# A normalised linear-attention layer on one core: the small matrix product associated the other way, output stores issued by ScalarE, set-up chunks moved

**Profile.** One profiled execution on the slowest core, in us unless ns is written; L12 is line 12 of the kernel. 1 busy time (PEld: TensorE's weight loads), 2 busy tenths in 40 slices (PEclk: granted clock), 3 DMA queues, 4 the chain that ended last, 5 costly groups with the idle time before them and its releaser, 6 DMA issues.

```text
span 2210.9 us, 62776 instructions
## 1 busy us (share of the span) xinstructions
PE 2153.4 (97%) x25965; PEld 1091.2 (49%) x25965; DVE 1657.6 (75%) x2267; ACT 1654.8 (75%) x2662; POOL 1428.7 (65%) x2066
## 2 busy tenths in 40 slices
PE   5999999999999999999999999999999999999999
PEld 4444445445445555445555455454545455554444
DVE  6999878876888778887788868887687876666620
ACT  5777767777777777777777777777777777777755
POOL 1688966666666666666666666666666666666610
PEclk6999999999999999999999999999999999999999
DMA  9234147754666546665576646676366654344335
GB/s 348 81 106 129 34 154 230 222 190 139 206 217 218 170 141 221 217 219 157 158 222 215 216 134 191 208 228 191 122 204 214 218 187 130 122 133 130 116 144 200
DMA packets 205501, 391.35 MB, mean 177 GB/s; under 512 B 19360, under 2 KB 20640, under 8 KB 205216
## 3 DMA queue, kind: packets, MB, share of 16 engines
q1 hardware_dynamic: 204576, 386.74, 54.8%
q10 hardware_dynamic: 640, 0.59, 0.1%
HBM read 253.04 MB, written 134.22 MB: 175 GB/s over the span
## 4 chain that ended last, share of the span: by engine, by line
PE 80%; DVE 10%; DMA 4%; issue 2%; POOL 2%; ACT 1%; SPq 0%; ACTq 0%; DVEq 0%
PE prod L908 15%; PE prod L910 15%; PE prod L909 15%; PE blend L943 10%; PE blend L945 9%; PE blend L944 9%; PE acc L926 6%; DVE kv L728 3%; DVE sigma L736 2%; DVE stats L676 2%; DMA out<-o_sb 2%; DMA ring<-in_x 1%; DVE sig_kv L742 1%; POOL kv L432 1%; DMA xs<-in_x 1%
## 5 line engine op out<-in xcount | busy, mean ns | idle before, releaser
L728 DVE TENSOR_TENSOR kv<-prod,bias 128x960 f32<-128x960 f32 x512 | 590.5, 1153 | 267.1 <-PE acc L926 145.0
L541 ACT ACTIVATE sq<-kv 128x960 f32<-128x960 f32 x512 | 513.3, 1003 | 334.5 <-DVE kv L728 278.1
L908 PE MATMUL prod<-w_hi,ring 128*128 128x480 f16 x2048 | 750.1, 366 | 13.0 <-POOL ring L416 9.1
L909 PE MATMUL prod<-w_lo,ring 128*128 128x480 f16 x2048 | 749.5, 366 | 1.7 <-issue 1.7
L910 PE MATMUL prod<-w_hi,ring 128*128 128x480 f16 x2048 | 749.5, 366 | 0.5 <-issue 0.5
L736 DVE TENSOR_REDUCE sigma<-sq 128x64 f32<-128x960 f32 x512 | 586.4, 1145 | 139.8 <-ACT sq L541 138.4
L432 POOL TENSOR_TENSOR kv<-kv,sig_kv 128x512 f32<-128x512 f32 x512 | 543.3, 1061 | 101.8 <-DVE sig_kv L742 97.7
L416 POOL TENSOR_TENSOR ring<-xa,ring 128x512 f16<-128x512 f32 x448 | 520.5, 1162 | 3.3 <-ACT ring L535 3.3
L421 POOL TENSOR_TENSOR kv<-sigma,eps_h 128x64 f32<-128x64 f32 x512 | 167.9, 328 | 486.9 <-ACT sigma L547 486.9
L561 ACT ACTIVATE o_sb<-blend,shift,out_scale 128x512 f32<-128x512 f32 x480 | 367.2, 765 | 59.2 <-DMA out<-o_sb 37.6
L526 ACT ACTIVATE xa<-xa,y_shift,y_scale 128x512 f32<-128x512 f32 x448 | 359.5, 803 | 53.2 <-DMA xa<-in_x 52.7
(11 more groups left out here) (136 smaller groups left out, 1087.0 us busy)
## 6 DMA issues: line engine op xcount, KB each, us to landing
out<-o_sb SPq DMA_DIRECT2D x480, 256.0 KB, 3.7
xa<-in_x SPq DMA_DIRECT2D x224, 512.0 KB, 4.6
xs<-in_x SPq DMA_DIRECT2D x416, 256.0 KB, 3.5
ring<-in_x SPq DMA_DIRECT2D x15, 1024.0 KB, 19.2
o_sb<-in_x SPq DMA_DIRECT2D x32, 256.0 KB, 2.7
out<-xs SPq DMA_DIRECT2D x32, 256.0 KB, 2.0
ring<-in_x SPq DMA_DIRECT2D x2, 512.0 KB, 18.2
ring<-in_L_conv_w_qkv SPq DMA_DIRECT2D x1, 768.0 KB
```

Of the source, the lines that this page charges most:

```text
L541: nc.scalar.activation(sq[:, :].rearrange("p (t h j) -> p t h j", t=GT, j=J), kv[:, s % KVS, :, :, 0:J], ACT.Square).then_inc(squared, 1)
L728: dve.tensor_tensor(kv[:, s % KVS, :, :, 0:J], prod[:, 2 * (s % 2):2 * (s % 2) + 2, 0:KV].rearrange("p t (h j) -> p t h j", j=J), bias[:, ...
L908: pe.matmul(o, hi, w_hi[:, a, :], start=a == 0, stop=False)
L909: pe.matmul(o, hi, w_lo[:, a, :], start=False, stop=False)
```

**Timings so far.**

| | before |
|---|---|
| time, median of 3 | 2210.76 us |
| the profiled execution | 2212.66 us, span 2210.9 us |
| TensorE busy | 2153.4 us, 97% |
| VectorE busy | 1657.6 us, 75% |
| ScalarE busy | 1654.8 us, 75% |
| GpSimd busy | 1428.7 us, 65% |
| ScalarE squares (L541) | 512 of 1003 ns, idle before them 334.5 us |
| ScalarE evacuations (L561) | 480 recorded of 765 ns, idle 59.2 us, 37.6 us of it for the store of the same buffer |
| ScalarE normalising (L526) | 448 of 803 ns, idle 53.2 us, 52.7 us of it for the load |
| stores (L353, SyncE) | 480 recorded of 256 KB, 3.7 us from issue to landing |

**Task.**

```python
def layer(x, w_qkv, b_qkv, kln_w, kln_b, vln_w, vln_b):
    y = group_norm(x, groups=32, eps=1e-5)                  # per image
    qkv = einsum('bchw,oc->bhwo', y, w_qkv) + b_qkv         # o = 768
    q, k, v = split(qkv.reshape(b, n, 16, 48), 3, axis=-1)  # 16 heads of 16
    k = layernorm(k, kln_w, kln_b)     # over the 16 of a head, std with ddof=1
    v = layernorm(v, vln_w, vln_b)
    kv = einsum('bnhd,bnhe->bhde', k, v) / n
    out = einsum('bnhd,bhde->bnhe', q, kv)
    return x + to_nchw(out)
```

**Patch.** The sums of k and v, S, are now accumulated transposed, and the small product is associated the other way: instead of U = S G (257 columns, copied to SBUF by ScalarE) and then U times L, TensorE makes T = S L, where L is kept in a packed form of 32 columns; VectorE spreads T over the diagonal blocks, and G times T follows. The factor per row that TensorE used to spread is now turned by a VectorE transpose. Output stores are issued by ScalarE, each after a wait for its own evacuation, and mostly after the rounding of a later step. ScalarE takes 14 set-up chunks instead of 15, the last two of slot 14 instead of slots 12 and 13; VectorE combines their sums after its last own chunks. At the last step of the projections the evacuations and stores stand around the squares.

```diff
--- before.py
+++ after.py
@@ -49,8 +49,8 @@
 MEAN = AGGR + 4
 FOLD = 8
 
-BY_ACT = [(4, 1), (5, 1), (6, 1), (7, 1), (8, 0), (8, 1), (9, 0), (9, 1), (10, 0), (10, 1), (11, 0), (11, 1), (12, 1),
-          (13, 0), (13, 1)]
+BY_ACT = [(4, 1), (5, 1), (6, 1), (7, 1), (8, 0), (8, 1), (9, 0), (9, 1), (10, 0), (10, 1), (11, 0), (11, 1), (14, 0),
+          (14, 1)]
 EARLY = 12
 
 OWN = 2 * EARLY - sum(i < EARLY for i, _ in BY_ACT)
...
@@ -106,10 +106,10 @@
         tab = sb("tab", [P, C_KEPT], fp32)
         ident = sb("ident", [P, P], fp32)
         g_mat = sb("g_mat", [P, 2, C + 1], fp32)
-        l_mat = sb("l_mat", [P, 2, P], fp32)
-        l_sc = sb("l_sc", [P, 2, P], fp32)
+        l_mat = sb("l_mat", [P, 2, PACK], fp32)
+        l_sc = sb("l_sc", [P, 2, PACK], fp32)
         s_mat = sb("s_mat", [P, 2, P], fp32)
-        u_mat = sb("u_mat", [P, 2, C + 1], fp32)
+        t_mat = sb("t_mat", [P, 2, P], fp32)
         m_hi = sb("m_hi", [P, 2, HALVES, P], fp16)
         m_lo = sb("m_lo", [P, 2, HALVES, P], fp16)
         stats = sb("stats", [P, HALVES, N // UNIT, 6], fp32)
...
@@ -168,14 +169,15 @@
         early = spare[:, 648:652].rearrange("p (a n) -> p a n", a=HALVES)
         junk = kv[:, 3, :, :, :].rearrange("p a h j -> p (a h j)").rearrange("p (i t) -> p i t", i=2)
         first_y = kv[:, 4, :, :, :].rearrange("p a h j -> p (a h j)")[:, 0:HALVES * STEP].rearrange("p (a t) -> p a t", a=HALVES)
-        l_mat2 = kv[:, 1, :, :, :].rearrange("p a h j -> p (a h j)")[:, 0:2 * P].rearrange("p (g c) -> p g c", g=2)
+        l_full, l_full2 = (kv[:, 1, :, :, :].rearrange("p a h j -> p (a h j)")[:, i * 2 * P:(i + 1) * 2 * P]
+                           .rearrange("p (g c) -> p g c", g=2) for i in range(2))
 
         prod = ctx.enter_context(nc.psum_tensor("prod", [P, 4, 512], fp32))
         blend = ctx.enter_context(nc.psum_tensor("blend", [P, 2, 512], fp32))
         acc = ctx.enter_context(nc.psum_tensor("acc", [P, 512], fp32))
         small = ctx.enter_context(nc.psum_tensor("small", [P, 512], fp32))
 
-        u_out = [small[:, 0:C + 1], acc[:, 2 * PACK:2 * PACK + C + 1]]
+        t_out = acc[:, 2 * PACK:4 * PACK].rearrange("p (g c) -> p g c", g=2)
         shift_out = acc[:, 512 - HALVES:512]
 
         hel = tab2[0:PAIR, C_HEL - C_KEPT:C_HEL - C_KEPT + 60].rearrange("p (v x) -> p v x", v=2)
...
@@ -346,12 +346,6 @@
                 if before >= 0:
                     sp.wait_ge(stats_done, 2 * IUNITS + before + 1)
                 sp.dma_start(chunk_at(n), x_v[b, :, c % 2, c // 2 * UNIT:(c // 2 + 1) * UNIT]).then_inc(xs_in[i], 16)
-
-            def store(k):
-                b, u, half = k // ISTEPS, k % ISTEPS // 2, k % 2
-                sp.wait_ge(evacuated, k + 1)
-                sp.dma_start(out_v[b, :, half, u * UNIT:(u + 1) * UNIT], out_at(k))\
-                  .then_inc(stored[out_place(k)[0]], 16)
 
             for c in range(PLACES):
                 load_chunk(1, c)
...
@@ -364,8 +358,6 @@
                     for c in chunks(b, j):
                         if b > 0 or c >= PLACES:
                             load_chunk(b + 1, c)
-                for k in mixes(s):
-                    store(k)
             for k in range(STEPS - OUTS - XSS, STEPS):
                 i, before = out_place(k)
                 sp.wait_ge(stored[i], 16 * (before + 1))
...
@@ -393,13 +385,13 @@
             ql = tab2[:, C_QL - C_KEPT:C_QL - C_KEPT + P]
             el = tab2[:, C_EL - C_KEPT:C_EL - C_KEPT + P]
             wide = [P, 2, P]
-            nc.gpsimd.tensor_tensor(l_mat[:, :, :], ql[:, None, :].to_broadcast(wide),
+            nc.gpsimd.tensor_tensor(l_full, ql[:, None, :].to_broadcast(wide),
                                     vlw.rearrange("p (g c) -> p g c", g=2), ALU.mult).then_inc(setup_lw, 1)
-            nc.gpsimd.tensor_tensor(l_mat2, el[:, None, :].to_broadcast(wide),
+            nc.gpsimd.tensor_tensor(l_full2, el[:, None, :].to_broadcast(wide),
                                     vlb.rearrange("p (g c) -> p g c", g=2), ALU.mult).then_inc(setup_lb, 1)
             pool.wait_ge(setup_lw, 1)
             pool.wait_ge(setup_lb, 1)
-            nc.gpsimd.tensor_tensor(l_mat[:, :, :], l_mat[:, :, :], l_mat2, ALU.add).then_inc(setup_l, 1)
+            nc.gpsimd.tensor_tensor(l_full, l_full, l_full2, ALU.add).then_inc(setup_l, 1)
 
             pool.wait_ge(setup_alpha, 1)
             pool.wait_ge(setup_copied, 3)
...
@@ -562,10 +554,11 @@
                                      scale=out_scale[:, b % 2, half:half + 1],
                                      bias=shift[:, b % 2, half:half + 1]).then_inc(evacuated, 1)
 
-            def copy_u(b):
-                act.wait_ge(u_prod, b + 1)
-                for g in range(2):
-                    nc.scalar.activation(u_mat[:, g, :], u_out[g], ACT.Copy).then_inc(u_ready, 1)
+            def store(k):
+                b, u, half = k // ISTEPS, k % ISTEPS // 2, k % 2
+                act.wait_ge(evacuated, k + 1)
+                act.dma_start(out_v[b, :, half, u * UNIT:(u + 1) * UNIT], out_at(k))\
+                  .then_inc(stored[out_place(k)[0]], 16)
 
             group_std(0)
             act.wait_ge(scale_ready, 1)
...
@@ -590,22 +583,30 @@
                     scale_rows()
                 if w == APART:
                     roots(w - 1)
-                if w < STEPS:
+                due = list(mixes(w + 1))
+                if w == STEPS - 1:
+                    evacuate(due[0])
+                    store(due[0])
+                    squares(w)
+                    evacuate(due[1])
+                    roots(w)
+                    store(due[1])
+                    due = due[2:]
+                elif w < STEPS:
                     squares(w)
                 if 1 <= w < APART:
                     roots(w - 1)
-                if w == STEPS - 1:
-                    evacuate(mixes(w + 1)[0])
-                    roots(w)
-                for k in mixes(w + 1):
-                    if w != STEPS - 1 or k > mixes(w + 1)[0]:
-                        evacuate(k)
+                for k in due[:-1]:
+                    evacuate(k)
+                    store(k)
+                if due:
+                    evacuate(due[-1])
                 if w + 3 < STEPS:
                     high(w + 3)
+                if due:
+                    store(due[-1])
                 if j == MEAN + 1 and b + 1 < B:
                     group_std(b + 1)
-                if 1 <= b <= B and j == 1 + later(b):
-                    copy_u(b - 1)
                 if APART <= w < STEPS - 1:
                     roots(w)
 
...
@@ -632,12 +633,11 @@
                                          first_slot(i)[:, half, h * UNIT:(h + 1) * UNIT]).then_inc(stats_done, 1)
                             placed[half] += 1
 
-            by_act = stats[:, 1, OWN:OWN + len(BY_ACT), :].rearrange("p n (k i) -> p n k i", k=2)
-            wide_act = [P, len(BY_ACT), 2]
+            by_act = stats[:, 1, OWN:OWN + len(BY_ACT) // 2, :].rearrange("p n (k i) -> p (n k) i", k=2)
 
             dve.memset(acc[:, :], 0.0)
             dve.memset(gn_eps[:, :], GN_EPS / Y_SCALE ** 2)
-            dve.memset(by_act[:, :, :, 0], UNIT / 2)
+            dve.memset(by_act[:, :, 0], float(UNIT))
             first_stats(range(0, 1))
             dve.wait_ge(stats_done, 4)
             for i, scale in enumerate((-1.0 / 32, -1.0)):
...
@@ -658,7 +658,9 @@
             first_stats(range(8, 9))
             dve.wait_ge(act_setup, 2)
             dve.wait_ge(setup_l, 1)
-            own(dve.tensor_reduce(gl_max[:, 0:2], g_mat[:, :, 0:C], AX.X, ALU.max, apply_absolute_value=True))
+
+            own(dve.tensor_reduce(l_mat[:, :, :], l_full.rearrange("p g (k c) -> p g c k", c=PACK), AX.X, ALU.add))
+            dve.tensor_reduce(gl_max[:, 0:2], g_mat[:, :, 0:C], AX.X, ALU.max, apply_absolute_value=True)
             dve.tensor_reduce(gl_max[:, 2:4], l_mat[:, :, :], AX.X, ALU.max, apply_absolute_value=True).then_inc(setup_rows, 1)
             dve.wait_ge(setup_amax, 1)
             own(dve.reciprocal(alpha, small[:, 256:256 + 32]))
...
@@ -708,18 +710,22 @@
                 own(dve.scalar_tensor_tensor(d_row[:, :], x_scale[:, i, :], Y_SCALE, inv_total[:, :],
                                              ALU.mult, ALU.mult))
 
-            def spread_diagonals(b):
-                if b >= 1:
-                    dve.wait_ge(shift_prod, b)
-                dve.tensor_scalar(s_mat[:, 0, :], ident[:, :], f_row[:, 0:1], None, ALU.mult)
-                dve.tensor_scalar(s_mat[:, 1, :], ident[:, :], f_row[:, 1:2], None, ALU.mult).then_inc(fold_ready, 1)
-
             def fold(b):
+
                 if b == 0:
                     dve.wait_ge(setup_scaled, 4)
-                dve.wait_ge(fold_prod, b + 1)
-                dve.tensor_tensor(l_sc[:, :, :], l_mat[:, :, :],
-                                  small[:, 0:2 * P].rearrange("p (g c) -> p g c", g=2), ALU.mult).then_inc(folded, 1)
+                else:
```

(76 more changed lines are left out.)

**Predicted.** TensorE, busy for 97% of the span, was taken to bound the kernel. 2210.8 - 10.4 (products) - 1.5 (start), and a little for the waits less something for collisions, gave 2199 us, range 2191 to 2210.

**Effect.** New time over old: 0.9919, so faster.

The changed kernel took 2193.95 us (median of 4 runs, 2190.71 to 2194.22) against 2210.62 us for the kernel before (median of 4, 2208.64 to 2214.9): 16.7 us less, a ratio of 0.9919 with a 95% interval of 0.9901 to 0.9936.

What follows compares the result with a forecast made beforehand.

Steps and rivals of the forecast that it cites:

- The product term: On TensorE, once per image: old 257-column product (9.9 us) and row-factor spreading (5.0) go, 32-column passes (4.5) come; net 10.4 us.
- The start: At set-up, VectorE reads its last four chunks before combining ScalarE's sums; aggregation at about 53.5 instead of 55.14, counted 1.5 us.
- The stores: Moving 480 stores to ScalarE costs nothing of itself and may spare some of its waits for transfers: 0 to 3 us.
- That the issues cost ScalarE little: On ScalarE, 0.33 us per store, 158 us in all, still fits the steps and the final stretch's 0.52 us idle.
- The side that the forecast feared: Issues on ScalarE delay roots and normalising, 0.05 us in some 450 steps reaching TensorE: 22 us, 2221 us; slower had chance 0.10.
- The reason given: On SyncE, loads no longer queue behind stores, which may spare part of ScalarE's few waits for transfers; 0 to 3 us.

**Why the prediction was right.**

The forecast was 2199 us with a range of 2191 to 2210, and 2193.95 us were measured. Its largest term, work that leaves TensorE's stream, was the right mechanism; the sizes of the terms are taken one by one below.

**The main cause is the work that the new association takes out of TensorE's stream.** With the association alone changed the kernel gained 11.2 us of the 16.7 (ratio 0.9949, interval 0.9936 to 0.9961). With one unread product of 257 columns and two of 128 columns per image put back on TensorE, and everything else as changed, 8 us of the gain were gone (2200.02 us). TensorE is busy for 97 to 98% of the span, and at the boundaries its trace has no gap in which such work could hide.

**The product term, forecast as 10.4 us, came out in size (11.2 us measured, 9 to 14 by the interval), in part by luck.** The forecast took the busy time of the old products (9.9 and 5.0 us in all) less 4.5 us for the new ones, which measured 4.3. In the path each boundary of two images became 0.50 us shorter (18.35 to 17.85 us for its four steps), and the group of steps with the old spreading product 0.44 us shorter (16.67 to 16.23). Eight images of 0.94 us are 7.5 us. Sums of busy time gave 10.6 (14.9 less 4.3), two fifths too much, since the runs of consecutive products overlap and each is counted to its end. The 32-column passes are not as cheap as their columns: in the chain four of them take 0.36 us, where four of 257 columns took 0.87. Their starts are 0.11 us apart, no closer than those of passes of 128 columns (eight in 0.89 us). Loading the weights takes 0.19 us each and overlaps the passes before; what sets the 0.11 us is not shown. The Trainium skill, in "TensorE: Matmul & The Clock Gate", section "LDWEIGHTS (loading the stationary operand)", says that the time of a weight load goes by its columns. The loads for 257 and for 32 moving columns, both of 128 columns of weights, took 0.19 us here, and loads of 32 columns of weights 0.11 us, which agrees in direction.

**Part of what made up for it lies at the first boundary**, steps 66 to 80, which the forecast had not looked at. With the association alone changed this stretch went from 63.41 to 61.21 us, 2.2 us less, where the two product terms give 0.95. Most of the rest is a wait of TensorE for ScalarE's copy of the old product, shown here in the kernel before, and that copy is gone.

```profile
272.11 0.67 PE L960 MATMUL small<-g_mat,s_mat 128*128 128x257 f32 x2
272.62 0.60 PE L960 MATMUL acc<-g_mat,s_mat 128*128 128x257 f32 x2
275.38 1.16 PE L970 MATMUL small<-l_sc,u_mat 128*128 128x128 f32 x8 [0.95 <-ACT u_mat L568]
```

At the later boundaries the copy was off the path: with the unread products on TensorE, but no copy, they took 18.51 us against 18.58 before. So the traces give 7.5 us, 1.2 at the first boundary and 0.3 at the last (from the last accumulation to the first mix behind it 5.13 us before, 4.35 after): 9.0 us, at the lower end of the measured interval. The rest of the 11.2 us is in short waits scattered over the images, whose lengths differ anyway (263.5 to 265.4 us for images 3 to 7 of the kernel before); one profile of each kernel can't assign them.

**The other 1.5 us of the first boundary are TensorE's clock, not its work.** In the changed kernel the stretch took 59.71 us. At its steps 72 and 73 TensorE waits 2.1 us for GpSimd in both kernels. In the kernel before the granted clock then stood at half, 1.2 GHz, for 3.4 us, and the same 128 products of an accumulation ran 1.62 us instead of 1.30. (The 40-slice row of the page, which shows this slice of 55 us as 9, 90% or more, is too coarse to show it.) The window rows give the busy time of PE, PEld, DVE, ACT and POOL, then the granted clock, the DMA share and GB/s; first the kernel before, then the changed one:

```profile
300.05 1.62 PE L926 MATMUL acc<-kv 128*32 128x32 f32 x128 [2.10 <-POOL kv L432]
300.69:304.10 3.41, 3.41 (x84) 1.73 (x71) 3.04 (x5) 1.96 (x3) 2.06 (x4) 0.50 0.02 5
```

```profile
296.95 1.30 PE L931 MATMUL acc<-kv 128*32 128x32 f32 x128 [2.09 <-POOL kv L424]
297.00:301.00 4.00, 4.00 (x142) 2.51 (x143) 3.77 (x7) 2.37 (x4) 2.06 (x4) 1.00 0.02 4
```

The three profiled executions with the old set-up chunks show this fall (the two steps took 12.63, 12.59 and 12.76 us), the four with the new ones do not (11.08 us each), wherever the stores were issued. No run separates the set-up from chance here: there is one profiled execution of each kernel. With the unread products on TensorE the clock stayed full, and the stretch took 61.24 us: that is the products' own cost, while the 1.5 us of the clock did not come back.

**The start, forecast as 1.5 us, gave 0.77 us in the traces of the two kernels, and 1.2 us in the mean of all seven.** The step that was mis-sized is the way from VectorE's statistics to TensorE. VectorE was early by 1.89 us, more than forecast, but TensorE was in the middle of 26 products that only keep it busy and made the mean 0.77 us earlier, not 1.89. The forecast followed VectorE alone and did not look at what TensorE's queue held at that point. The other traces agree: with the old set-up TensorE began the mean 0.06 us after VectorE's aggregation had ended, with the new one 0.9 to 1.5 us after.

**The stores, forecast as 0 to 3 us and entered in the sum as nothing, gave 5.0 us when they alone were moved** (ratio 0.9978, interval 0.9970 to 0.9987), and about 3 us on top of the rest, where the intervals overlap. This is most of the 5 us by which the forecast of 2199 us was too high. That the issues cost ScalarE little was right: 0.34 us each, and in the final stretch it still idles 0.52 us before each evacuation. The side that the forecast feared, a delay of the roots that reaches TensorE for 22 us, did not come. In the chain that ended last, landings of stores make 2% of the span before, and the page of the changed kernel no longer lists them. The reason given, that loads no longer stand behind stores in SyncE's queue, holds only in part. With the loads again made to wait for each evacuation, but the stores on ScalarE, the kernel took 2191.01 us, no more than the changed one. So it is not the wait inside SyncE's queue but the issues there, or the stores' place behind the waits of other loads; these two were not told apart. The Trainium skill says in "DMA: Bandwidth & Descriptors", section "Issuing engines are not separate DMA queues", that starting transfers from several engines saves only the time of the sequencer that starts them. The sizes agree with that: on SyncE an issue took 0.43 us and its landing came 3.7 us after it, and the end moved by 3 to 5 us, though ScalarE's waits for loads and stores fell from 90 to 10 us.

**Sum.** 11.2 us for the association and 5.0 for the stores, each measured alone, and 1.2 for the start, read from the traces, are 17.4 us; 16.7 were measured together. The first two are uncertain by some 3 and 2 us, and the stores brought only about 3 us on top of the rest, so the agreement is partly luck. The set-up chunks and the reordering around the last squares were not run by themselves. Everything but the stores brought 14.2 us (2195.3 us), 3 more than the association alone, with intervals that overlap; the start (1.2) and the clock near step 72 (1.5) would fill that. From the last bias addition to the last accumulation it took 8.24 us in the old order (8.78 with the stores alone moved) and 7.52, 7.12 and 7.52 us in the new one, but 8.73 in the new order with the unread products, so a gain of up to 1 us there is not shown. Behind it the traces of both kernels keep the same pace, one mix in 1.29 us.

**What to carry to other kernels.**

Where one engine is busy for 97% of the span, look for small work in its stream that repeats per stage: an order of two matrix products that keeps the narrow side moving takes it out, though below some width a pass gets no cheaper (here 0.11 us at 1, 32 and 128 float32 columns). Read such a saving from two starts in the chain, not from sums of busy time. Idle time that shrank on an engine off the path (here 80 us) was worth a small fraction of itself (3 to 5 us), and a hand-over that comes earlier helps only if the receiver's queue is free at that moment. Before a difference in one stretch is put down to the change, compare the granted clock of that stretch in both traces.

**What the runs showed of the hardware.**

- Passes of float32 products, each behind a weight load of 128x128, start 0.11 us apart in a row, whether they are 1, 32 or 128 columns wide, and 0.22 us apart at 257 columns (the second of a row of 1 or 32 columns follows 0.03 us after the first). In the chain of the kernel before eight of 128 columns take 0.89 us and four of one column 0.34, four of 257 columns 0.87; in the changed kernel four of 32 columns take 0.36.

```profile
1067.73 0.89 PE small L970 x8
1068.62 0.34 PE acc L975 x4
```

- Behind a wait of 2.1 us TensorE's granted clock fell to half for 3.4 us in three traces (near 300 us), and stayed full in four with the same wait. Where it fell, two steps took 12.6 to 12.8 us instead of 11.1.
- One 256 KB store takes 0.34 us of issue on ScalarE's queue (338 to 433 ns over 480 stores); on SyncE, between loads, the same issue took 0.43 us at the median and up to 1.7 us.

```profile
L353 SPq DMA_DIRECT2D out<-o_sb x480: 332/431/1725, 288.5 to 2205.8; - x160
```

```profile
L560 ACTq DMA_DIRECT2D out<-o_sb x480: 338/338/433, 285.4 to 2187.3; - x160
```

The first of these two lines is the kernel before, the second the changed one (min/median/max ns of an issue).
